# The gating multiply of the second phase on GpSimd in halves, in place of VectorE

**Trace summary.** How to read it: one execution, slowest core, us unless ns; L and a number is a source line. 1 busy time by engine, 2 the same in 40 slices (tenths; PEclk the granted TensorE clock), 3 DMA queues, 4 the chain that set the end, 5 groups by cost and what they waited for, 6 DMA issues and landing times.

```text
span 1395.1 us, 25324 instructions
## 1 busy us (share of the span) xinstructions
PE 1378.1 (99%) x10184; PEld 1112.0 (80%) x10184; DVE 855.2 (61%) x1418; ACT 452.9 (32%) x665; POOL 71.2 (5%) x134
## 2 busy tenths in 40 slices
PE   6999999999999999999999999999999999999999
PEld 5787787877877877878778888888888888888887
DVE  4782743635616527346269877766777666777664
ACT  4544334333343253343444422222222222222211
POOL 1200201002002011020000000000000000000000
PEclk9999999999999999999999999999999999999999
DMA  8215424143352063341448766566666656666551
GB/s 264 93 53 177 141 89 155 48 155 112 113 175 84 34 204 111 109 136 53 165 135 283 279 237 229 213 206 232 218 231 225 215 207 229 221 230 227 212 206 61
DMA packets 157683, 236.02 MB, mean 169 GB/s; under 512 B 9982, under 2 KB 120446, under 8 KB 156030
## 3 DMA queue, kind: packets, MB, share of 16 engines
q1 hardware_dynamic: 153118, 231.31, 48.0%
q0 software_dynamic: 3840, 1.97, 0.5%
q10 hardware_dynamic: 608, 1.11, 0.3%
HBM read 156.76 MB, written 77.59 MB: 168 GB/s over the span
## 4 chain that ended last, share of the span: by engine, by line
PE 96%; ACT 1%; issue 1%; DVE 1%; SPq 1%; DMA 0%; DVEq 0%
PE bank_a L1196 25%; PE chain_a L1235 25%; PE bank_bc L1196 19%; PE chain_c L1235 12%; PE chain_b L1235 6%; PE bank_bc L1129 4%; PE bank_bc L1147 4%; ACT b L588 1%; DMA w_f<-in_L_ffn_A 0%; DVE b L841 0%; ACT w L619 0%; PE bank_bc L1155 0%; PE bank_bc L1105 0%; ACT w_f L563 0%; DVE s L841 0%
## 5 line engine op out<-in xcount | busy, mean ns | idle before, releaser
L1235 PE MATMUL chain_a<-w,op 128*128 128x512 f32 x1536 | 364.1, 389 | 0.0
L1196 PE MATMUL bank_a<-slot,w 128*128 128x512 f32 x1536 | 362.7, 392 | 0.5 <-ACT w_f L563 0.4
L1235 PEld LDWEIGHTS chain_a<-w,op 128*128 128x128 f32 x1536 | 288.2, 188 | 59.8
L1196 PEld LDWEIGHTS bank_a<-slot,w 128*128 128x128 f32 x1536 | 285.3, 188 | 61.8 <-issue 1.4
L1196 PE MATMUL bank_bc<-slot,w 128*128 128x512 f32 x1152 | 268.4, 391 | 0.0
L1196 PEld LDWEIGHTS bank_bc<-slot,w 128*128 128x128 f32 x1152 | 215.1, 188 | 50.7 <-issue 6.5
L1235 PE MATMUL chain_c<-w,op 128*128 128x512 f32 x768 | 184.5, 389 | 0.0
L1235 PEld LDWEIGHTS chain_c<-w,op 128*128 128x128 f32 x768 | 144.1, 188 | 29.9
L948 DVE TENSOR_TENSOR io<-chain_a,io 128x512 f32<-128x512 f32 x128 | 88.3, 690 | 121.5 <-PE chain_a L1235 121.4
L668 ACT ACTIVATE op<-p 128x512 fp32r<-128x512 f32 x96 | 57.1, 626 | 294.4 <-DVE p L910 231.7
L774 DVE TENSOR_TENSOR slot<-b,slot 128x1024 fp32r<-128x1024 f32 x32 | 39.9, 1247 | 183.8 <-ACT slot L595 183.8
(11 more groups left out here) (69 smaller groups left out, 904.9 us busy)
## 6 DMA issues: line engine op xcount, KB each, us to landing
x_in<-in_x SPq DMA_DIRECT2D x64, 512.0 KB, 4.7
p<-h_dram SPq DMA_DIRECT2D x32, 1024.0 KB, 7.7
gt<-g_dram SPq DMA_DIRECT2D x256, 128.0 KB
io<-in_x SPq DMA_DIRECT2D x32, 1024.0 KB, 5.3
out<-io SPq DMA_DIRECT2D x31, 1024.0 KB, 3.9
h_dram<-out_t SPq DMA_DIRECT2D x96, 256.0 KB, 2.1
h_dram<-out_u SPq DMA_DIRECT2D x8, 1024.0 KB, 5.0
b_stage<-in_L_ffn_B SPq DMA_DIRECT2D x8, 512.0 KB, 4.3
```

The lines of the kernel that those rows point to most:

```text
L1196: last = nc.tensor.matmul(up_bank(j, m), w7[j][:, a, c, m * P:(m + 1) * P], o[:, b, c % 2, :], start=(first and c == 0 and i == 0), stop=( ...
L1235: last = nc.tensor.matmul(chain_of(q, j), o[:, a, kt, :], w[:, b, kt, :], start=(first and kt == 0 and i == 0), stop=(kt == HK - 1 and i = ...
```

**Old kernel.**

| | before |
|---|---|
| median of 3 runs | 1396.17 us (1395.94 to 1396.44) |
| the profiled execution: time, span | 1396.85 us, 1395.1 us |
| PE busy | 1378.1 us, 99% |
| VectorE (DVE) busy | 855.2 us, 61% |
| ScalarE (ACT) busy | 452.9 us, 32% |
| GpSimd (POOL) busy | 71.2 us, 5% |
| granted TensorE clock, every slice | 9 tenths or more |
| share of PE in the chain that ended last | 96% |

**Task.**

```python
def cond(x, weights, condition):                  # one 64x64 matrix for each batch item
    return einsum('bct,bcd->bdt', x, weights[condition])

def ffn(x, A, B, Wr):                             # x as rows (8192, 1024)
    scores = x @ Wr.T                             # 64 experts
    top_vals, top_idx = top_k(scores, 16)
    G = zeros((N, 64)).at[rows, top_idx].set(softmax(top_vals))
    h = einsum('nd,krd->nkr', x, A)               # 64 experts, rank 16: 1024 columns
    return einsum('nkr,kdr->nd', h * G[:, :, None], B) * 2.0

out = x + ffn(cond(x, L0_cond_weights, itok_B_0_15), A, B, Wr)
```

**Patch.** GpSimd gates each pair in two instructions, the first for rows of h in chunks 0 to 3 (`ks`), the second for 4 to 7; each adds 1 to `gated`, so everyone who waits for a pair's gating waits for twice the count. VectorE's `gate` and its three calls are gone.

```diff
@@ spread_gates
-                    sp.wait_ge(gated, q - 1)
+                    sp.wait_ge(gated, 2 * (q - 1))
@@ gpsimd, after the conditioning weights and order_b
+            def gate(q, half):
+
+                if half == 0:
+                    pool.wait_ge(gt_landed[q % 2], 16 * MC * (q // 2 + 1))
+                    pool.wait_ge(p_in[q % 2], 16 * (q // 2 + 1))
+                ks = slice(half * HK, (half + 1) * HK)
+                nc.gpsimd.tensor_tensor(p32[q % 2][:, ks, :], p32[q % 2][:, ks, :], gt[q % 2][:, ks, :],
+                                        ALU.mult).then_inc(gated, 1)
+
+            for q in range(PAIRS):
+                for half in range(2):
+                    gate(q, half)
@@ scalar, operand_hi
-                    act.wait_ge(gated, q + 1)
+                    act.wait_ge(gated, 2 * (q + 1))
@@ vector
-            def gate(q):
-                dve.wait_ge(gt_landed[q % 2], 16 * MC * (q // 2 + 1))
-                dve.wait_ge(p_in[q % 2], 16 * (q // 2 + 1))
-                nc.vector.tensor_tensor(p32[q % 2][:, :, :], p32[q % 2][:, :, :], gt[q % 2][:, :, :],
-                                        ALU.mult).then_inc(gated, 1)
-
@@ vector, combine
-                    dve.wait_ge(gated, q + 1)
+                    dve.wait_ge(gated, 2 * (q + 1))
@@ vector, the order of the work
                     if not more and j == 4:
-                        gate(0)
                         combine(0, S1)
...
-            gate(1)
             combine(1, S1)
...
                 add(q, 0)
                 if more:
-                    gate(q + 1)
                     combine(q + 1, S1)
```

**Outcome.** New time over old: 1.0044, so close to no change.

The changed kernel takes 1402.74 us (median of 7 runs, 1398.88 to 1405.73) against 1396.44 us of the kernel before on the same chip (1395.94 to 1396.61). The ratio is 1.0044, 95% interval 1.0034 to 1.0053: slower by some 6 us, and no longer steady, for its runs spread over 7 us where those of before spread over 0.7.

A forecast was written before the change was run, and what follows sets the result against it. TensorE was taken to bound the second phase, busy for all 19.04 us of a pair's period. With 0 us saved on its path and 0 added, the forecast was 1396.1 us, 8 in 10 between 1394.8 and 1397.8.

The forecast's parts named there:

- TensorE alone sets the time of the phase: Second phase: TensorE is busy for all 19.04 us of a pair's period, VectorE for 13.64; a shorter VectorE gains nothing.
- The room behind the gating: Second phase: the add freeing chain_a ends at 811.24, the product needing the bank starts at 812.39, 1.15 us to spare.
- When the gates land: Loads for a pair's gating: last of the gates' eight issued at about 816 us, landing estimated at 820.
- How long GpSimd needs: Two GpSimd multiplies of 128x1024 per pair: estimated 1 to 2.1 us each, 2.1 to 4.2 us a pair.
- The rival that was named: Second phase: on-chip memory contention, GpSimd 9 us or more a pair, about 1426 us; slower by over 0.2% given 0.12.
- An earlier start at the head of the phase: Start of the second phase: GpSimd may begin gating sooner, not standing in VectorE's order; no size given.

**Why the prediction was wrong.**

It was predicted that the time stays (1396.1 us, at most 1397.8); it became 1402.74 us. The main cause: the gating is the last link of a chain that begins when a pair's gates land, GpSimd's two halves make that link 4.75 us long where VectorE's pass took 2.28, and VectorE, which stands in order at the first sum of the gated h (`combine(q + 1, S1)`), keeps from TensorE the add that product 4 of the pair at work waits for. With that add and one more made ahead of the sum, and GpSimd's work unchanged, the time was 1397.86 us: 1.5 of 6.3 us left. With a third pass of GpSimd per pair it was 1434.12 us. A pair is gated while the one before it is multiplied; the first add named below is that of the pair being multiplied, and it is that pair that stalls.

- **TensorE alone sets the time of the phase: right, as long as the gating ends in time.** TensorE has no gap in a pair whose gates land in time, before or after. The step from there to "nothing is lost" was not right: without its gating VectorE was to make the adds earlier, but it stood 70.1 us in all at the first sums of the gated h, and in the pair that stalled the adds came late.
- **The room behind the gating: right.** The prediction put the latest harmless end of a pair's gating at 827.6 us, 4.07 us after the first add (at 823.53 in the kernel before). The stalls give 4.16: GpSimd's start is harmless up to 21.57 us behind the phase's first product, its 4.75 us end at 26.32, and the first add starts at 22.16 to 22.18.
- **When the gates land: the step that failed.** It was estimated that they land at about 820 us, 4 us behind the issue of the last of the eight loads at 816, and no row stood behind the 4 us. In two traces of the changed kernel GpSimd, which waits for that landing, starts 5.1 to 8.0 us behind the last issue, and in the pair that stalled 6.3 us (805.75 against 799.47), 2.05 us after the first add. In the pairs that follow in that trace it starts 0.5 to 3.1 us ahead of the first add. That VectorE had no idle time before its gating in the kernel before says only that the loads came before its turn.
- **How long GpSimd needs: too short, the second error of the same sum.** 2.1 to 4.2 us a pair were estimated from a copy of 1.04 us; the traces show 4.75 to 5.3, mostly, and up to 6.3 before the phase. The Trainium skill, GPSIMD Engine Reference, section "Elementwise — side-by-side cycle accounting", gives 4497 ns for an add of 2048 elements and 2293 on VectorE; this case's traces come near (4.75 us for two multiplies of 1024, and 2.28 us). With the landing at 820 even 4.75 us would have ended at 824.8, below the limit of 827.6; with 5.1 to 8.0 us from the last issue at 816.2 they end between 826.1 and 829.0, on both sides of it.
- **The rival that was named: right in its path, wrong in its cause and its threshold.** It had the two engines hold each other up in on-chip memory until GpSimd needs 9 us or more a pair, VectorE stand at the first sum with the adds behind it, and TensorE lose 1 us or more in each of some 30 pairs: 1426 us. The standing VectorE and the late adds came. But its condition was worked out from a landing at 820; with landings about the first add less than 5 us are enough, and in the pair that stalled GpSimd took 4.75 us, about its shortest, while VectorE stood still. By these figures the limit for the landing moved by 4.75 - 2.28 = 2.47 us, from 1.9 us after the first add to 0.6 us before it, where the landing falls now on the one side and now on the other.
- **An earlier start at the head of the phase: it came, and cost.** GpSimd gated pair 0 at 743.40 us instead of VectorE's 761.09. There it met VectorE's last work of the first phase and made two instructions of 0.42 us last 2.63 and 2.44. With VectorE gating pairs 0 and 1 and GpSimd all others the kernel took 1397.86 us, 4.9 less than with all on GpSimd. That this goes by way of pair 2's loads, issued 1.4 to 1.9 us later in two traces of the changed kernel, is argued and not shown: two kernels with the same gating of pairs 0 and 1 issued them no more than 0.2 us later in the one execution traced of each.

Of the 6 us, pairs 0 to 2 alone on GpSimd cost 3.0 and pairs 3 to 31 alone 2.1 (both medians, each about 1.4 us uncertain). In the two traces of the changed kernel the lost time follows the landings: one late pair in the execution of 1399.36 us, four in that of 1404.72 us; that the whole spread of its times comes from there is not shown. In the second a stall of 3.24 us was followed by a product at a lower clock, which cost another 1.6.

**What to carry to other kernels.**

An instruction that never waits shows that its input came before its turn, not by how much; before moving it to a slower engine look at the landing itself, and take the slower engine's full time from there. An engine that works in order hands a wait on to all that stands behind it: what the bottleneck needs (here the adds) belongs ahead of the first instruction that waits for the moved work. Moving work off an engine that does not set the time wins nothing by itself, and the room that is given up is paid for in the tail of the landing times.

**What the runs showed of the hardware.**

VectorE's instructions with two operands in SBUF, the on-chip memory, did not run beside GpSimd's multiply: 0.42 us became 2.63 and 2.44, and a split of h of 0.68 us became up to 2.90, while the adds, which read one operand from PSUM, kept their 0.69 us. The Trainium skill, SBUF — State Buffer, section "SBUF: two separate sides", calls the shared pair of ports "an exclusive lock, not a bandwidth split", held for a whole instruction; the traces agree. And TensorE's clock: it was at 1.00 after 2.64 us without a matmul and at a mean of 0.63 over the 4.6 us after 3.24 us, but with the third pass at 1.00 after 3.17 us and at a mean of 0.65 over the 4.6 us after 2.18 us. The length of the wait alone did not decide it.
